# Dividing by the softmax sum after the weighing of the values, in a fused Perceiver layer

## What was changed

The exponentials are no longer multiplied by the inverse sums. They are transposed and weigh the values as they are, and each batch's weighed values are multiplied by the inverse sums afterwards. These must lie along other axes by then, (head dimension, query) in place of (head, query), so VectorE spreads them into a masked matrix `inv_q`, and four small matmuls with a constant matrix of zeros and ones, `head_dims`, turn them over into a free part of PSUM bank 6. The value bias can no longer be added there; as each row of probabilities sums to one, it is multiplied once by the output projection and added to that projection's bias. For this `wo` is loaded ahead of three of the first four context tiles. The exponentials of all groups get two buffers, in turn.

```diff
@@ -100,6 +100,8 @@
         expert_from = sb("expert_from", [P, E])
         group_mask = sb("group_mask", [P, D])
         neg_half = sb("neg_half", [P, T])
+        same_query = sb("same_query", [P, S])
+        head_dims = sb("head_dims", [P, GH * HD])
 
         wq, wk, wv, wo = (sb(n, [P, DC, D]) for n in ("wq", "wk", "wv", "wo"))
         sq, sk, sv, so = (sb(n, [P, DC, D]) for n in ("sq", "sk", "sv", "so"))
@@ -149,7 +151,7 @@
         xn_all = cut([T, D], E * EW)
         xnT_all = cut([DC, TOK], E * EW)
 
-        work = sb("work", [P, 2 * G * K + G * K + DC * KT * 2 * P])
+        work = sb("work", [P, G * K + 2 * G * K + DC * KT * 2 * P])
         at = [0]
 
         def piece(n):
@@ -158,10 +160,8 @@
             return work[:, at[0] - n:at[0]]
 
         s_m = [piece(K) for g in range(G)]
-        p_exp = [piece(K) for g in range(G)]
-        p_n1 = piece(G * K).rearrange("p (g k) -> p g k", g=G)
+        p_exp = [piece(G * K).rearrange("p (g k) -> p g k", g=G) for j in range(2)]
         pT = [piece(KT * 2 * P).rearrange("p (k n) -> p k n", k=KT) for c in range(DC)]
-        p_n = [sb("p_n0", [P, G, K]), p_n1]
         at[0] = 0
         xg = piece(D)
         xgT = piece(D).rearrange("p (c k) -> p c k", c=DC)
@@ -182,10 +182,12 @@
 
         v_end = [sb(f"v_end{j}", [G, D]) for j in range(BT)]
         s_min = sb("s_min", [P, G])
-        p_sum = sb("p_sum", [P, G])
+        p_sum = [sb(f"p_sum{i}", [P, G]) for i in range(2)]
         p_inv = sb("p_inv", [P, G])
+        inv_q = [sb(f"inv_q{i}", [P, G, S]) for i in range(2)]
         p_end = sb("p_end", [G, P])
         o_even = sb("o_even", [P, DC, S])
+        o_both = sb("o_both", [P, DC, S])
         oT = sb("oT", [P, DC, P])
 
         x1 = sb("x1", [P, D])
@@ -291,7 +293,8 @@
             sem(n) for n in ("ktail_ps", "tails_evac", "vtail_ps", "xb_ready"))
         k_ps, k_evac, v_ps, v_evac, batch_ready = (
             sem(n) for n in ("k_ps", "k_evac", "v_ps", "v_evac", "batch_ready"))
-        s_ps, s_masked, exp_done, p_normed = (sem(n) for n in ("s_ps", "s_masked", "exp_done", "p_normed"))
+        s_ps, s_masked, exp_done, inv_ready = (sem(n) for n in ("s_ps", "s_masked", "exp_done", "inv_ready"))
+        bias_ps, bias_ready = sem("bias_ps"), sem("bias_ready")
         pT_ps, pT0_evac, pT1_evac, end_ps, end_evac, o_ps, o_evac = (
             sem(n) for n in ("pT_ps", "pT0_evac", "pT1_evac", "end_ps", "end_evac", "o_ps", "o_evac"))
         y_ps, var1_ready, rstd1_ready, xn1_ready, x1T_ps, x1T_evac = (
@@ -345,9 +348,10 @@
                              ctxT.rearrange("(c p) (t j) k -> p c t j k", p=P, j=BT)[:, :, t, j, 0:KM]
                              ).then_inc(ctx_in[j], 16)
 
-            for j in range(BT):
+            load_context(0, 0)
+            sp.dma_start(wo[:, :, :], halves(woT)).then_inc(wo_in, 16)
+            for j in range(1, BT):
                 load_context(0, j)
-            sp.dma_start(wo[:, :, :], halves(woT)).then_inc(wo_in, 16)
             for dst, src in ((sq, sqT), (sk, skT), (sv, svT), (so, soT), (wr, routerT)):
                 sp.dma_start(dst[:, :, :], halves(src)).then_inc(self_in, 16)
             sp.dma_start(bg_c[:, :, :], gate_b).then_inc(self_in, 16)
@@ -473,7 +477,7 @@
             g.tensor_tensor(rstd0[:, :], rstd0[:, :], neg_half[:, :], ALU.pow).then_inc(rstd0_ready, 1)
 
             pool.wait_ge(xn0_ready, T)
-            pool.wait_ge(small_in, 16 * 4)
+            pool.wait_ge(bias_ready, 1)
             g.tensor_tensor(x_all[:, :, :], x_all[:, :, :],
                             bo_b[:, :].unsqueeze(1).to_broadcast([P, T, D]), ALU.add).then_inc(xb_ready, 1)
 
@@ -625,6 +629,12 @@
                 ins = mm(bank[2][:, 0:D], ctx_tail[:, c, :, :].rearrange("p g b -> p (g b)"), wv[:, c, :],
                          start=(c == 0), stop=(c == DC - 1))
             ins.then_inc(vtail_ps, 1)
+            pe.wait_ge(wo_in, 16)
+            pe.wait_ge(small_in, 16 * 4)
+            for c in range(DC):
+                ins = mm(bank[3][:, 0:D], cols[:, 2, c:c + 1].to_broadcast([P, P]), wo[:, c, :],
+                         start=(c == 0), stop=(c == DC - 1))
+            ins.then_inc(bias_ps, 1)
             pe.wait_ge(tails_evac, 1)
 
             def first(t, n=0):
@@ -658,6 +668,7 @@
                 i = j % 2
                 if first(b):
                     pe.wait_ge(tails_evac, 2)
+                    pe.wait_ge(bias_ready, 1)
                 if c == 0:
                     pe.wait_ge(k_evac, b + 1)
                     pe.wait_ge(batch_ready, b + 1)
@@ -674,20 +685,20 @@
             def turn(t, j, c):
 
                 b = t * BT + j
-                pe.wait_ge(p_normed, 4 * b + 2 * c + 2)
+                pe.wait_ge(exp_done, 4 * b + 2 * c + 2)
                 if first(b):
                     pe.wait_ge(q0_evac, 2 * NCH)
                 if c == 1:
                     if not first(b):
                         pe.wait_ge(o_evac, b)
-                    nc.tensor.transpose(bank[6][0:G, P:2 * P], p_n[j % 2][:, :, KM:K].squeeze(2),
+                    nc.tensor.transpose(bank[6][0:G, P:2 * P], p_exp[j % 2][:, :, KM:K].squeeze(2),
                                         ident[:, :]).then_inc(end_ps, 1)
                 if not first(b):
                     pe.wait_ge(pT0_evac if c == 0 else pT1_evac, b)
                 for kt in range(KT):
                     for g in range(2):
                         ins = nc.tensor.transpose(bank[4 + c][:, kt * 2 * P + g * P:kt * 2 * P + (g + 1) * P],
-                                                  p_n[j % 2][:, 2 * c + g, kt * P:(kt + 1) * P], ident[:, :])
+                                                  p_exp[j % 2][:, 2 * c + g, kt * P:(kt + 1) * P], ident[:, :])
                 ins.then_inc(pT_ps, 1)
 
             def weigh(t, j):
@@ -697,6 +708,11 @@
                 pe.wait_ge(pT0_evac, b + 1)
                 pe.wait_ge(end_evac, b + 1)
                 pe.wait_ge(vend_in[j], 16 * (t + 1))
+                pe.wait_ge(inv_ready, b + 1)
+                for g in range(G):
+                    at_o = 64 * (g % 2)
+                    mm(bank[6][at_o:at_o + 64, 2 * P + (g // 2) * S:2 * P + (g // 2 + 1) * S], head_dims[:, :],
+                       inv_q[j % 2][:, g, :], start=True, stop=True)
                 for c in range(DC):
                     if c == 1:
                         pe.wait_ge(pT1_evac, b + 1)
@@ -829,8 +845,6 @@
 
             def attend_project(t):
 
-                if first(t, 1):
-                    pe.wait_ge(wo_in, 16)
                 pe.wait_ge(o_evac, BT * t)
                 if not first(t, 1):
                     pe.wait_ge(s1_ready, t - 1)
@@ -1007,10 +1021,10 @@
                     for g in range(G):
                         if cross:
                             act.wait_ge(s_masked, 4 * b + g + 1)
-                            if not (isinstance(b, int) and b == 0):
-                                act.wait_ge(p_normed, 4 * (b - 1) + g + 1)
-                            a.activation(p_exp[g][:, :], s_m[g][:, :], ACT.Exp, bias=s_min[:, g:g + 1], scale=-1.0,
-                                         accum_out=p_sum[:, g:g + 1]).then_inc(exp_done, 1)
+                            if g == 0 and not (isinstance(b, int) and b < 2):
+                                act.wait_ge(inv_ready, b - 1)
+                            a.activation(p_exp[i][:, g, :], s_m[g][:, :], ACT.Exp, bias=s_min[:, g:g + 1], scale=-1.0,
+                                         accum_out=p_sum[i][:, g:g + 1]).then_inc(exp_done, 1)
                         if g == 1 and j == 2 and close:
                             act.wait_ge(x2T_ps, t - 1)
                             a.copy(xn2T[:, :, :], aside).then_inc(x2T_evac, 1)
@@ -1098,6 +1112,10 @@
                         bank[4 + 2 * n + oc][:, :].rearrange("p (b q) -> p b q", q=S), cols[:, 0, oc:oc + 1],
                         q_factor[:, :].unsqueeze(1).to_broadcast([P, 512 // S, S]), ALU.add, ALU.mult
                         ).then_inc(q0_evac, 1)
+            step(w.memset(head_dims[:, :], 0.0))
+            for h in range(GH):
+                w.memset(head_dims[h * S:(h + 1) * S, h * HD:(h + 1) * HD], 1.0)
+            w.tensor_reduce(same_query[:, :], ident[:, :].rearrange("p (h q) -> p q h", q=S), AX.X, ALU.add)
             dve.wait_ge(ktail_ps, 1)
             for oc in range(DC):
                 ins = w.tensor_scalar(k_tail[:, oc, :], bank[1][:, oc * B:(oc + 1) * B], cols[:, 1, oc:oc + 1], None,
@@ -1105,6 +1123,8 @@
             ins.then_inc(tails_evac, 1)
             dve.wait_ge(vtail_ps, 1)
             w.tensor_tensor(v_tail_m[:, :], bank[2][:, 0:D], group_mask[:, :], ALU.mult).then_inc(tails_evac, 1)
+            dve.wait_ge(bias_ps, 1)
+            w.tensor_tensor(bo_b[:, :], bo_b[:, :], bank[3][:, 0:D], ALU.add).then_inc(bias_ready, 1)
 
             w.memset(sign[:, 0:1], 1.0)
             w.tensor_scalar(sign[:, 1:2], dw[:, :], -1.0, None, ALU.mult)
@@ -1126,13 +1146,14 @@
```

(29 more changed lines are left out.)

## The computation

```python
q_s = _split_heads(q @ wq.T + bq)
k_s = _split_heads(k @ wk.T + bk)
v_s = _split_heads(v @ wv.T + bv)
score = jnp.einsum('bhqd,bhkd->bhqk', q_s, k_s) * scale
score = jnp.where(mask == 0, jnp.float32(-10000.0), score)
attn = jax.nn.softmax(score, axis=-1)
out = jnp.einsum('bhqk,bhkd->bhqd', attn, v_s)
out = out.transpose(0, 2, 1, 3).reshape(B, S, H * Dh)
return out @ wo.T + bo
...
x = x + _L0_xattn_ref(_layernorm(x), ctx_1024, ctx_1024, mask, ...)
x = x + _L0_attn_ref(_layernorm(x), ...)
x = x + _L0_ffn_ref(_layernorm(x), ...)
```

## Baseline

| | before |
|---|---|
| time, median of 3 runs | 563.27 us (560.94 to 563.66) |
| the profiled execution's own time | 558.1 us |
| its span | 556.3 us |
| TensorE matmul busy | 489.1 us (88%) |
| TensorE weight load busy | 334.5 us (60%) |
| VectorE busy | 336.4 us (60%) |
| ScalarE busy | 209.4 us (38%) |
| GpSimd busy | 168.9 us (30%) |
| mean granted TensorE clock | 0.957 of 2.4 GHz |
| chain that ended last: TensorE | 71% |
| chain that ended last: VectorE | 9% |

### One profiled run, no edit

One profiled execution on the slowest core, in us unless ns is written; L12 is line 12 of the kernel. 1 busy time (PEld: TensorE's weight loads), 2 busy tenths in 40 slices (PEclk: granted clock), 3 DMA queues, 4 the chain that ended last, 5 costly groups with the idle time before them and its releaser, 6 DMA issues.

```text
span 556.3 us, 13656 instructions
## 1 busy us (share of the span) xinstructions
PE 489.1 (88%) x4128; PEld 334.5 (60%) x4129; DVE 336.4 (60%) x1282; ACT 209.4 (38%) x603; POOL 168.9 (30%) x255
## 2 busy tenths in 40 slices
PE   0999999998998998998998995668987999999992
PEld 0666676775675775775775773534654566566661
DVE  5455667588688678678679678464472333333331
ACT  0255544454454444444444542113322333333330
POOL 4400041143143143233233232132522343343322
PEclk9999999899999999999999997568988999999998
DMA  8511704005104105111010001511211222222221
GB/s 237 178 41 46 261 21 152 23 30 144 36 29 146 34 29 149 31 43 33 19 47 10 0 9 37 200 30 19 49 19 30 38 38 38 39 41 43 42 35 19
DMA packets 34792, 34.31 MB, mean 62 GB/s; under 512 B 8152, under 2 KB 29920, under 8 KB 34768
## 3 DMA queue, kind: packets, MB, share of 16 engines
q1 hardware_dynamic: 29840, 27.95, 17.0%
q0 software_dynamic: 4928, 6.05, 6.9%
HBM read 27.95 MB, written 6.13 MB: 61 GB/s over the span
## 4 chain that ended last, share of the span: by engine, by line
PE 71%; issue 9%; DVE 9%; POOL 4%; DMA 4%; ACT 1%; POOLq 1%; DVEq 0%; ACTq 0%; SPq 0%
PE bank L755 13%; PE bank L640 9%; PE bank L652 8%; PE bank L743 7%; PE bank L669 5%; PE bank L689 4%; PE bank L771 3%; PE bank L848 3%; PE bank L709 2%; DMA work<-expert_x,get_i 2%; DVE attT_bd L1272 2%; PE bank L795 2%; PE bank L712 2%; PE bank L866 2%; PE bank L838 1%
## 5 line engine op out<-in xcount | busy, mean ns | idle before, releaser
L755 PE MATMUL bank<-arena,work 128*128 x184 | 90.3, 637 | 4.8 <-issue 3.5
L1012 ACT ACTIVATE work<-work,s_min 128x257 f32<-128x257 f32 x128 | 64.1, 503 | 55.6 <-DVE s_min L1125 55.6
L1125 DVE CUSTOM_DVE_ANT_0 work<-bank,mask_add 128x257 f32<-128x257 f32 x128 | 49.3, 423 | 41.7 <-PE bank L669 40.6
L640 PE MATMUL bank<-arena,wk 128*128 128x256 f32 x256 | 65.2, 399 | 0.0
L504 POOL DMA_INDIRECT out<-work,add_i x23 | 36.4, 1583 | 89.7 <-DVE work L1205 80.0
L755 PEld LDWEIGHTS bank<-arena,work 128*128 128x128 f32 x184 | 35.3, 202 | 45.2 <-issue 44.9
L652 PE MATMUL bank<-wv,arena 128*128 128x256 f32 x256 | 60.9, 381 | 0.2
L669 PE MATMUL bank<-arena 32*64 32x257 f32 x512 | 46.8, 401 | 8.9 <-DVE s_min L1125 5.2
L640 PEld LDWEIGHTS bank<-arena,wk 128*128 128x128 f32 x256 | 47.3, 194 | 10.4 <-issue 3.4
L652 PEld LDWEIGHTS bank<-wv,arena 128*128 128x128 f32 x256 | 48.3, 190 | 8.6 <-issue 2.4
L1221 DVE SCALAR_TENSOR_TENSOR work<-bank,bu_c,work 128x128 f32<-128x128 f32 x92 | 25.9, 344 | 35.3 <-ACT work L972 34.4
(11 more groups left out here) (208 smaller groups left out, 835.2 us busy)
## 6 DMA issues: line engine op xcount, KB each, us to landing
arena<-in_ctxT SPq DMA_DIRECT2D x32, 256.0 KB, 2.8
arena<-in_gate_w SPq DMA_DIRECT2D x8, 512.0 KB, 5.5
arena<-in_up_w SPq DMA_DIRECT2D x8, 512.0 KB, 6.5
arena<-in_down_w SPq DMA_DIRECT2D x8, 512.0 KB, 7.3
x_all<-in_x SPq DMA_DIRECT2D x1, 1024.0 KB, 5.7
expert_x<-xn SPq DMA_DIRECT2D x8, 128.0 KB, 1.8
out<-y SPq DMA_DIRECT2D x8, 128.0 KB, 1.7
v_end<-v_tail_d SPq DMA_DIRECT2D x32, 4.0 KB
```

What stands on the lines that cost most here:

```text
L640: ins = mm(bank[0][:, oc * KM:(oc + 1) * KM], wk[:, c, oc * P:(oc + 1) * P], ctx_b[j][:, c, :], start=(c == 0), stop=(c == DC - 1))
L755: ins = mm(bk[:, :], xgT[:, c, :], arena[:, bass.ds(w + (k * DC + c) * F, F)], start=(c == 0), stop=(c == DC - 1))
L1012: a.activation(p_exp[g][:, :], s_m[g][:, :], ACT.Exp, bias=s_min[:, g:g + 1], scale=-1.0, accum_out=p_sum[:, g:g + 1]).then_inc(exp_done, 1)
L1125: w.tensor_tensor_reduce(out=s_m[g][:, :], in0=bank[2 + g % 2][:, 0:K], in1=mask_add[:, :], scale=1.0, scalar=BIG, op0=ALU.add, op1=ALU.mi ...
```

## Forecast, written ahead of the run

The prediction took TensorE to bound the kernel where the change acts. From 563.3 us it added 14 for matmuls and 1 at the start, and took off 12 for VectorE's relief: 566 us, range 556 to 574 us.

## Measured

New time over old: 1.0053, so slower.

| | before | after |
|---|---|---|
| time, median of 20 executions each | 559.9 us (557.3 to 563.9) | 563.58 us (561.7 to 565.5) |
| ratio, 95% interval | | 1.0053 (1.0028 to 1.0078) |
| the profiled execution's own time; its span | 558.1; 556.3 us | 562.92; 561.1 us |
| matmul busy; VectorE busy | 489.1; 336.4 us | 500.4; 297.0 us |

The change makes the kernel slower by half a per cent: 3.0 us between the means, 3.7 between the medians. The first median of before, 563.27 us, came from three executions; with 17 more it is 559.9 us. Some executions of the kernel before, in the comparisons further down, ran over 1.5% longer than its fastest one at a lower clock, and the ratios leave them out.

What follows compares the result with a forecast made beforehand.

Steps and rivals of the forecast that it cites:

- TensorE bounds the loop, a saving on VectorE is worth only the idle time it ends: Loop: TensorE busy 33.89 of 34.00 us, later 31.37; VectorE savings are worth only about 2.6 us idle time per tile.
- The 34 us that the prediction calls a tile: Loop: the tile length against which TensorE's busy time and about 2.6 us of idle time were set.
- The four matmuls take 0.45 us per batch, 14 us in all, paid nearly in full: TensorE, each batch: eight added records at 54 to 61 ns, about 0.45 us, 14 us in 32 batches.
- The bias product and what stands beside it cost about 1 us at the start: Start: bias product through the output projection and the VectorE work beside it add about 1 us.
- VectorE's relief gives back 1.6 us per tile, 12 us in all: Loop from tile 1: 1.5 us less VectorE work per batch ends TensorE idle time, 1.6 us per tile, 12 in all.
- 563.3 + 14 + 1 - 12 = 566 us: Whole kernel: 563.3 us before, plus 14 matmuls, plus 1 at the start, minus 12 VectorE relief.
- The base: Whole kernel: the 563.3 us taken as the time before the change, from which the sum started.
- The other side, 555 us, if groups of columns overlapped and relief ended nearly all waits: Loop: overlapping matmuls cost 0.25 us per batch (8 us), relief gives 17 us; chance of over 0.5% faster 0.25.

## Looking back

### Why the prediction came near the time with terms that were off

The main cause of the slowdown is a stall at the start, about 2 us of the 3 to 4: GpSimd's 4.5 us addition to `x_all`, which used to run at 15 us unseen, now waits for the bias product, runs at 26.65 us and holds back the first batch's queries, so that TensorE's first scores start at 31.91 and not at 28.77 us. With that addition alone moved behind the first tile's preparation the kernel took 561.65 us, ratio to before 1.0003 (0.997 to 1.0036), where the changed kernel had 1.0053 (1.0028 to 1.0078) and, measured again, 1.0063. The bias part alone on the old kernel gave 1.0086. The loop, where the change was meant to act, came out nearly even: it added 1 to 2 us at full clock, that is in span times mean granted clock (the share of its 2.4 GHz that TensorE was given).

- *TensorE bounds the loop, a saving on VectorE is worth only the idle time it ends.* Right. In the first tile, without idle time, the period grew from 31.25 to 32.67 us by the matmuls and VectorE's 7 us of relief bought nothing. The 34 us that the prediction calls a tile are the length of a stretch of the trace; a later tile takes 41 us.
- *The four matmuls take 0.45 us per batch, 14 us in all, paid nearly in full.* The size of one group was near: 0.36 us. The step that failed is "paid nearly in full". Put alone on the old kernel they cost 6.5 us at full clock, out of 11.5 us of engine time; left out of the changed kernel they gave back 7 to 8. From the second tile on a good part of them fell into time that TensorE spent waiting, for self-attention above all: the waits in the loop shrank from 14.3 to 10.8 us, and a later tile grew by 0.4 us, not by 1.4.
- *The bias product and what stands beside it cost about 1 us at the start.* This failed as well. The product itself took 0.9 us; the wait it put ahead of GpSimd's long addition took 2.5 us more. The diff shows it: one changed `wait_ge`, with the first batch's preparation behind it in GpSimd's fixed order, and the addition's 4.52 us stand in the trace of before. I priced the work that was added, not the work that was moved.
- *VectorE's relief gives back 1.6 us per tile, 12 us in all.* Right in that it comes in one batch of four, and twice too large. (Seven tiles at 1.6 us are also 11.2, not 12.) With the matmuls in place it gave 0.2 us in the second tile and 0.9 us in the fifth (41.40 to 40.54 us), all in one batch of four. It ended 5.5 us of TensorE's waits (10.8 to 5.3 us). By difference it is 5 to 6 us as well: 2.4 for the start and 6.5 for the matmuls would make 8.9, and the changed kernel shows 3.5. With VectorE's passes put back, unread, the changed kernel took 4 to 5 us more at full clock.
- *563.3 + 14 + 1 - 12 = 566 us.* The terms add up to 3 us, close to the measured 3 to 4 us, and that is luck: cost and gain were oversized alike, about twofold, and the start undersized. The base was 3.4 us too high: the median of three executions, where twenty gave 559.9 us.
- *The other side, 555 us, if groups of columns overlapped and relief ended nearly all waits.* Neither came. The matmuls took 45 ns per record, 0.36 us per batch and not 0.25, and 3.7 us of waits for self-attention remained of 6.2.

GpSimd's addition also held up VectorE at the start: the 256-column `tensor_scalar` that started 0.02 us behind GpSimd's addition took 4.63 us, and 0.38 us once the addition was moved. The Trainium skill ("SBUF — State Buffer", section "Who interferes with whom") has it that the two engines share a port pair to SBUF that one of them holds for a whole instruction, against `tensor_scalar` in its faster two-port modes among others. The trace agrees.

The stall also has a second price, through the clock. In the traces of four kernels with the stall (the changed one, the one without the four matmuls, the bias part alone, the passes put back) TensorE ran 3.4 us at half clock behind it, from 33.6 to 34.5 us on, which is 1.7 us lost; in a second trace of the changed kernel it did not, and in the three traces without the stall it kept the full clock there. How much of the 3 us this makes stays open: over all executions the changed kernel lost 26.8 us to a lower clock (29.8 when measured again), and 27.0 us with the addition moved.

### What to carry to other kernels

Where a change puts a new producer ahead of an operation, price the whole operation and what stands behind it in that engine's order, not the new product alone. A cost on the busiest engine is paid in full only in stages without waits; in a stage with waits, cost and relief fall into the same idle time and must not be summed as if they were independent. And where TensorE already idles at one place of each tile, taking work off it there may lower its clock and give nothing, as it did here.

### What the runs showed of the hardware

- Leaving 11.5 us of matmuls out of the changed kernel made it no faster (565.58 us, against 563.58 and 565.49 us for the changed kernel, measured twice). The mean time lost to low clock was 36.8 us per execution, and 26.8 to 29.8 us with the matmuls in. In five tiles TensorE went to 1.2 GHz for 3.4 us, each time during or within 0.9 us behind a wait of 1.03 us for self-attention; ahead of the first three it had been busy 1.26 to 1.27 of 2.3 us.
- Putting back VectorE passes whose results nobody reads cost 22 to 24 us (587.61 us): 4 to 5 us of it at full clock, the rest through a clock that stayed at 1.2 GHz for 6.8 us in each of five tiles.
- Four fp32 matmuls with 64 weight columns and 32 moving ones took 0.36 us, 45 ns per record, between 27 ns (32 weight columns, 64 moving) and 121 ns (128 weight columns, 32 moving) in the old kernel.
- A VectorE `tensor_scalar` of 256 columns, 0.38 to 0.51 us otherwise, took 4.63 or 4.64 us in three traces in which it started 0.02 us behind a GpSimd addition of 4.5 us.
